# Unsplit fp32 operands for the value sums and the global rows of a windowed attention

## What was changed

v, its shifted copy, the transposed probabilities and those of the global rows are kept whole, as fp32, in one buffer each. ScalarE's copy out of PSUM is then all that is done to them; VectorE's subtractions for them go, with their semaphore, and TensorE waits for the copy. The sum with v is two plain fp32 matmuls instead of six fp32r passes, and the global rows are nine plain fp32 matmuls with 48 columns of weights instead of eighteen passes with 96. The copy into `vb` moves half the bytes. Scores and projections stay as they were. (`stage` is given back by ScalarE's read of v; counts of semaphores follow.)

```diff
-BY_ACT = [u for u in UNITS if u[:2] in ("sg", "up")]
+BY_ACT = [u for u in UNITS if u[:2] in ("sg", "up") or u[0] == "v"]
...
-        vp = [s0(f"vp{n}", [P, VT, 2 * HD], F32R) for n in "hl"]
-        vb = [s0(f"vb{n}", [P, NT, 2 * HD], F32R) for n in "hl"]
+        vp = s0("vp", [P, VT, 2 * HD])
+        vb = s0("vb", [P, NT, 2 * HD])
...
-        pgT = s0("pgT", [P, VT, 2, GR], F32R)
-        og = s0("og", [2 * GR, 2 * HD])
+        pgT = s0("pgT", [P, VT, GR])
+        og = s0("og", [GR, 2 * HD])
...
-        pT = [s0(f"pT{n}", [P, 2, 2 * P], F32R) for n in "hl"]
+        pT = s0("pT", [P, 2, 2 * P])
...
-                nc.scalar.activation(vp[0][:, a:b, :], src, ACT.Copy).then_inc(qkv_hi, 1)
+                nc.scalar.activation(vp[:, a:b, :], src, ACT.Copy).then_inc(stage_read_act, 1)
...
-                    nc.scalar.activation(pT[0][:, n % 2, :], ps_t[:, 0:2 * P], ACT.Copy).then_inc(pt_hi, 1)
+                    nc.scalar.activation(pT[:, n % 2, :], ps_t[:, 0:2 * P], ACT.Copy).then_inc(pt_copied, 1)
...
                 def transposed(n):
                     pe.wait_ge(p_norm, after(i, NS, n + 1))
-                    pe.wait_ge(pt_lo, after(i, NP, n))
+                    pe.wait_ge(pt_copied, after(i, NP, n))
...
-                    pe.wait_ge(pt_lo, after(i, NP, n + 1))
+                    pe.wait_ge(pt_copied, after(i, NP, n + 1))
...
                     o = ps_o[:, t * P:(t + 1) * P]
-                    three(o, [vp[m][:, t, hs] for m in range(2)], [pT[m][:, n % 2, 0:P] for m in range(2)],
-                          True, False)
-                    three(o, [vb[m][0:KB, t, hs] for m in range(2)],
-                          [pT[m][0:KB, n % 2, P:2 * P] for m in range(2)], False, True).then_inc(pv_done, 1)
+                    nc.tensor.matmul(o, vp[:, t, hs], pT[:, n % 2, 0:P], start=True, stop=False,
+                                     skip_group_check=True)
+                    nc.tensor.matmul(o, vb[0:KB, t, hs], pT[0:KB, n % 2, P:2 * P], start=False, stop=True,
+                                     skip_group_check=True).then_inc(pv_done, 1)
...
                 def global_values():
-                    pe.wait_ge(pt_lo, after(i, NP, NP))
+                    pe.wait_ge(pt_copied, after(i, NP, NP))
                     for t in range(VT):
-                        for n in range(2):
-                            ins = nc.tensor.matmul(ps_s[0:2 * GR, 0:2 * HD],
-                                                   pgT[:, t].rearrange("p n g -> p (n g)"), vp[n][:, t, :],
-                                                   start=t == 0 and n == 0, stop=t == VT - 1 and n == 1,
-                                                   skip_group_check=True)
+                        ins = nc.tensor.matmul(ps_s[0:GR, 0:2 * HD], pgT[:, t], vp[:, t, :],
+                                               start=t == 0, stop=t == VT - 1, skip_group_check=True)
...
-            def v_lo(i, v):
-                ...
-                V.tensor_tensor(vp[1][:, a:b, :], src, vp[0][:, a:b, :].bitcast(F32), ALU.subtract)\
-                    .then_inc(stage_read_dve, 1 + LATE if v == 3 and isinstance(i, int) else 1)
...
-                def probs_lo(n):
-                    dve.wait_ge(pt_hi, after(i, NP, n + 1))
-                    V.tensor_tensor(pT[1][:, n % 2, :], ps_t[:, 0:2 * P], pT[0][:, n % 2, :].bitcast(F32),
-                                    ALU.subtract).then_inc(pt_lo, 1)
...
                         if s == 4:
                             clip(j, 0)
-                        if s:
-                            probs_lo(NT * j + s - 1)
                     glu(j, 1, (1,))
                     clip(j, 1)
-                    probs_lo(NT * j + NT - 1)
...
-                    if j == 1:
-                        dve.wait_ge(pt_hi, after(i, NP, NP))
-                        V.tensor_tensor(pgT[:, :, 1, :], ps_t[:, 0:VT * GR].rearrange("p (t g) -> p t g", t=VT),
-                                        pgT[:, :, 0, :].bitcast(F32), ALU.subtract).then_inc(pt_lo, 1)
```

More of the change, by code:

```diff
@@ L60 @@
 NEXT = 6
+NEXT_V = 4
 LATE = 4
 NU = len(UNITS)
-BY_ACT = [u for u in UNITS if u[:2] in ("sg", "up")]
+BY_ACT = [u for u in UNITS if u[:2] in ("sg", "up") or u[0] == "v"]
 BY_DVE = [u for u in UNITS if u not in BY_ACT]
@@ L175, in build @@
         pg = s0("pg", [GR, TP])
-        pgT = s0("pgT", [P, VT, 2, GR], F32R)
-        og = s0("og", [2 * GR, 2 * HD])
-        og_sum = s0("og_sum", [2 * GR, 2, GLOBALS])
-        pT = [s0(f"pT{n}", [P, 2, 2 * P], F32R) for n in "hl"]
+        pgT = s0("pgT", [P, VT, GR])
+        og = s0("og", [GR, 2 * HD])
+        og_sum = s0("og_sum", [GR, 2, GLOBALS])
+        pT = s0("pT", [P, 2, 2 * P])
         oT = [s0(f"oT{n}", [P, 2, T], F32R) for n in "hl"]
@@ L281, in build @@
         stage_read_act = sem("stage_read_act")
-        qkv_hi = sem("qkv_hi")
         vb_ready = sem("vb_ready")
+        qk_hi = sem("qk_hi")
         scores_full = sem("scores_full")
@@ L292, in build @@
         pt_full = sem("pt_full")
-        pt_hi = sem("pt_hi")
-        pt_lo = sem("pt_lo")
+        pt_copied = sem("pt_copied")
         pv_done = sem("pv_done")
@@ L402, in _ @@
             with sp.Fori(0, PAIRS) as i:
-                sp.wait_ge(stage_read_dve, read_dve(i - 1, "v3"))
-                for n in range(2):
[L408 to L412, removed]
+                sp.wait_ge(stage_read_act, read_act(i - 1, "v3"))
+                sp.dma_start(vb[0:WIN - P, :, :], vp[0:WIN - P, 1:VT, :]).then_inc(vb_ready, 16)
+                sp.dma_start(vb[WIN - P:KB, :, :],
+                             vp[HALF:HALF + GLOBALS, 0:1, :].broadcast_to([GLOBALS, NT, 2 * HD]))\
+                    .then_inc(vb_ready, 16)
             sp.wait_ge(w_lo, after(PAIRS - 2, NW, 7))
@@ L474, in _ @@
             step(nc.gpsimd.memset(og_sum[:], 0.0))
[L475 to L478, removed]
+            step(nc.gpsimd.affine_select(out=og_sum[:], in_=og_sum[:], compare_op=ALU.not_equal, fill=1.0,
+                                         base=0, pattern=[[-HALF, 2], [-1, GLOBALS]], channel_multiplier=1))
             step(nc.gpsimd.memset(mask[:], 0.0))
@@ L568, in _ @@
         def _(act):
-            for s_, per in ((qkv_hi, 8 - NEXT), (exp_done, NS), (stage_read_act, NA), (pt_hi, NP), (tanh_done, 4),
+            for s_, per in ((exp_done, NS), (qk_hi, 2), (stage_read_act, NA - NEXT_V), (pt_copied, NP), (tanh_done, 4),
                             (h_hi, 6), (out_hi, 3), (w_hi, 4)):
@@ L598, in next_qkv, with copy_q @@
                 split_hi(i, n, qkv_pieces[n])
-            def q_hi(i, j):
+            def copy_q(i, j):
                 act.wait_ge(stage_full, full(i, f"q{j}"))
@@ L603, in q_hi, with copy_k @@
                 nc.scalar.activation(qT[0][:, HALF:HALF + T], stage_of(f"q{j}"), ACT.Copy, scale=-SCALE)\
-                    .then_inc(qkv_hi, 1)
-            def k_hi(i, j):
+                    .then_inc(qk_hi, 1)
+            def copy_k(i, j):
                 act.wait_ge(stage_full, full(i, f"k{j}"))
@@ L609, in k_hi, with copy_v @@
                     ins = nc.scalar.activation(dst, src, ACT.Copy)
-                ins.then_inc(qkv_hi, 1)
-            def v_hi(i, v):
+                ins.then_inc(qk_hi, 1)
+            def copy_v(i, v):
                 a, b = V_TILES[v]
@@ L628, in _ @@
             act.wait_ge(zeroed, 1)
-            q_hi(-1, 0)
-            k_hi(-1, 0)
+            copy_q(-1, 0)
+            copy_k(-1, 0)
             act.wait_ge(scT_full, 1)
@@ L633, in _ @@
             for v in range(4):
-                v_hi(-1, v)
+                copy_v(-1, v)
             def body(i, more):
@@ L664, in up @@
                     nc.scalar.activation(ff[:, 2], stage_of(f"up{c}{j}"), ACT.Identity,
-                                         bias=up_bias(c, j), scale=0.5).then_inc(stage_read_act, 1)
+                                         bias=up_bias(c, j), scale=0.5)\
+                        .then_inc(stage_read_act, 1 + NEXT_V if j == 1 and c == 1 and not more else 1)
                 def hidden_hi(j, c):
@@ L674, in hidden_hi, with copy_probs @@
                         nc.scalar.activation(hh[0][:, c, cols], ff[:, 2, cols], ACT.Copy).then_inc(h_hi, 1)
-                def probs_hi(n):
+                def copy_probs(n):
                     act.wait_ge(pt_full, after(i, NP, n + 1))
                     act.wait_ge(pv_done, after(i, NP, n - 1))
-                    nc.scalar.activation(pT[0][:, n % 2, :], ps_t[:, 0:2 * P], ACT.Copy).then_inc(pt_hi, 1)
+                    nc.scalar.activation(pT[:, n % 2, :], ps_t[:, 0:2 * P], ACT.Copy).then_inc(pt_copied, 1)
                 def head(j):
@@ L692, in head @@
                         if s:
-                            probs_hi(NT * j + s - 1)
+                            copy_probs(NT * j + s - 1)
                         if s == 6:
@@ L712, in head @@
                                 even_expert(i, {4: 0, 5: 1, 7: 2}[s])
-                    probs_hi(NT * j + NT - 1)
```

(60 more changed lines are left out.)

## The computation

```python
def _L0_attn_ref(hidden_states, Wq, Wk, Wv, Wo):
    q = (hidden_states @ Wq).reshape(bsz, q_len, NUM_HEADS, HEAD_DIM).transpose(0, 2, 1, 3)
    ...  # k and v in the same way
    mask = _sliding_mask(q_len, q_len)[None, None]   # |q - k| < 32, or q < 16, or k < 16
    scores = jnp.einsum('bhqd,bhkd->bhqk', q, k) * SCALING + mask
    attn = jax.nn.softmax(scores.astype(jnp.float32), axis=-1).astype(q.dtype)
    out = jnp.einsum('bhqk,bhkd->bhqd', attn, v)
    out = out.transpose(0, 2, 1, 3).reshape(bsz, q_len, NUM_HEADS * HEAD_DIM)
    return out @ Wo
...
xn = _layernorm(x, axis=-1)
x = x + _L0_attn_ref(xn, ...) + _L0_ffn_ref(xn, ...)   # 16 experts, top 4
xn = _layernorm(x, axis=-1)
x = x + _L1_attn_ref(xn, ...) + _L1_ffn_ref(xn, ...)   # recurrence; 16 routed experts
```

## Where the time went without the edit

| | |
|---|---|
| time, median of 3 runs | 973.5 us (972.07 to 976.13) |
| profiled execution: time from first to last instruction (its span) | 975.0 us |
| mean granted clock of TensorE | 0.961 |
| TensorE matmuls (PE) busy | 890.4 us, 91% |
| TensorE weight loads (PEld) busy | 778.2 us, 80% |
| VectorE (DVE) busy | 739.2 us, 76% |
| ScalarE (ACT) busy | 436.0 us, 45% |
| GpSimd (POOL) busy | 258.9 us, 27% |
| chain that ended last | PE 44%, issue 24%, DVE 18%, ACT 6% |

### One profiled run, no edit

One profiled execution on the slowest core, in us unless ns is written; L12 is line 12 of the kernel. 1 busy time (PEld: TensorE's weight loads), 2 busy tenths in 40 slices (PEclk: granted clock), 3 DMA queues, 4 the chain that ended last, 5 costly groups with the idle time before them and its releaser, 6 DMA issues.

```text
span 975.0 us, 17461 instructions
## 1 busy us (share of the span) xinstructions
PE 890.4 (91%) x5653; PEld 778.2 (80%) x5668; DVE 739.2 (76%) x1649; ACT 436.0 (45%) x929; POOL 258.9 (27%) x219
## 2 busy tenths in 40 slices
PE   4889899989998999899899989999998699888888
PEld 2678798879887988888798879888888677887877
DVE  4668858885888588778958885887688688777765
ACT  2345425552654356345525552654345254233331
POOL 6222403140314123223404140313110201243532
PEclk9989899989998999999999989999998989999999
DMA  4140130013101210320130012101300200113131
GB/s 148 39 88 11 66 55 32 11 65 54 43 0 65 54 43 13 81 57 11 64 54 32 11 65 54 43 0 42 77 2 1 78 11 1 45 45 89 44 89 44
DMA packets 25881, 44.49 MB, mean 46 GB/s; under 512 B 2912, under 2 KB 19696, under 8 KB 24832
## 3 DMA queue, kind: packets, MB, share of 16 engines
q1 hardware_dynamic: 19712, 23.20, 10.5%
q0 software_dynamic: 6144, 20.98, 6.3%
HBM read 32.63 MB, written 1.05 MB: 35 GB/s over the span
## 4 chain that ended last, share of the span: by engine, by line
PE 44%; issue 24%; DVE 18%; ACT 6%; POOL 4%; DMA 2%; DVEq 1%; ACTq 1%; SPq 0%; POOLq 0%
PE stage L877 11%; PE stage L879 10%; PE stage L878 10%; DVE pg L1484 3%; DVE ff L1502 3%; POOL edwl L559 3%; DVE sm L1458 2%; DVE pTl L1471 2%; PE ps_s L1073 2%; PE ps_o L878 2%; ACT ff L664 2%; ACT pr L644 2%; PE ps_o L879 1%; PE ps_t L1015 1%; PE ps_o L877 1%
## 5 line engine op out<-in xcount | busy, mean ns | idle before, releaser
L644 ACT ACTIVATE pr<-sm,nm 128x208 f32<-128x208 f32 x128 | 59.7, 466 | 192.6 <-DVE nm L1458 192.4
L877 PE MATMUL stage<-xTh,guwh 128*128 128x512 f32 x256 | 104.6, 409 | 3.7 <-DVE acc L1536 3.7
L500 POOL TENSOR_TENSOR guwl<-gu_raw,guwh 128x512 fp32r<-128x512 f32 x32 | 41.7, 1316 | 242.4 <-ACT guwh L585 242.3
L879 PE MATMUL stage<-xTh,guwl 128*128 128x512 f32 x256 | 101.6, 397 | 0.0
L878 PE MATMUL stage<-xTl,guwh 128*128 128x512 f32 x256 | 101.0, 395 | 0.0
L1536 DVE SCALAR_TENSOR_TENSOR acc<-stage,scores,acc 128x256 f32<-128x256 f32 x128 | 53.1, 477 | 39.6 <-PE stage L879 39.6
L514 POOL TENSOR_TENSOR hhl<-ff,hhh 128x1024 fp32r<-128x1024 f32 x16 | 38.3, 2391 | 162.7 <-ACT hhh L674 162.7
L1015 PE MATMUL ps_t<-ident,pr 128*128 128x128 f32 x256 | 50.8, 280 | 26.1 <-DVE pTl L1471 25.3
L877 PE MATMUL stage<-dnwh,hhh 128*128 128x256 f32 x256 | 74.2, 290 | 0.3
L1015 PEld LDWEIGHTS ps_t<-ident,pr 128*128 128x128 f32 x256 | 33.6, 142 | 50.5 <-DVE pTl L1471 34.1
L878 PE MATMUL stage<-dnwl,hhh 128*128 128x256 f32 x256 | 72.5, 283 | 0.0
(11 more groups left out here) (403 smaller groups left out, 3052.7 us busy)
## 6 DMA issues: line engine op xcount, KB each, us to landing
gu_raw<-in_L_ffn_gate_up_proj POOLq DMA_DIRECT2D x16, 512.0 KB, 3.7
dn_raw<-in_L_ffn_down_proj POOLq DMA_DIRECT2D x16, 256.0 KB, 3.7
vbh<-vph SPq DMA_DIRECT2D x8, 512.0 KB, 4.6
vbl<-vpl SPq DMA_DIRECT2D x8, 512.0 KB, 7.6
eg_raw<-in_L_ffn_w_gate SPq DMA_DIRECT2D x16, 176.0 KB
eg_raw<-in_L_ffn_w_up SPq DMA_DIRECT2D x16, 176.0 KB
ed_raw<-in_L_ffn_w_down SPq DMA_DIRECT2D x16, 176.0 KB
qkv_raw<-in_L_attn_Wq POOLq DMA_DIRECT2D x8, 256.0 KB, 2.9
```

The source lines that it names most:

```text
L500: nc.gpsimd.tensor_tensor(piece[1], piece[2], piece[0].bitcast(F32), ALU.subtract).then_inc(w_lo, 1)
L644: nc.scalar.activation(pr[:, n % 2, 0:KW], sm[:, n % 2, :], ACT.Exp, bias=nm[:, n % 2:n % 2 + 1], scale=-1.0, accum_out=rs[:, n % 2:n % 2 ...
L877: nc.tensor.matmul(out_, a[0], b[0], start=start, stop=False, skip_group_check=True)
L879: return nc.tensor.matmul(out_, a[1], b[0], start=False, stop=stop, skip_group_check=True)
```

## Measured

Change in run time: -6.5%.

The changed kernel takes 911.4 us (median of 4 runs, 908.18 to 913.76) where the kernel before takes 974.7 us (4 runs, 972.07 to 976.13): a ratio of 0.935, 95% interval 0.931 to 0.939. The profiled execution spans 906.5 us, and TensorE's mean granted clock went from 0.961 to 0.993.

A forecast was written before the change was run, and what follows sets the result against it. TensorE was taken to set the pace inside a head, VectorE at the end of a pair's second head. Passes 30, global rows -16, wait 18 and clock 10 sum to 42 us less: 932 us, range 908 to 953.

The forecast's parts named there:

- passes: Sum with v: four fp32 records replace six passes, 0.23 us less in each of 128 tiles, 30 us, nearly all on the path.
- global rows: Global rows of a pair: 9 matmuls become 18 records, 4.1 us against 2.15 us; eight pairs cost 16 us more.
- wait: TensorE's wait before the transposes at the end of a pair's second head: 18 us back of 25.3 us.
- clock: Granted clock, 0.89 over a pair's second head, was to fall more seldom: about 10 us less.
- the lighter load of VectorE: VectorE loses 0.42 us a tile, more than TensorE's 0.23 us, so TensorE stays the pace; no term in the sum.
- the subtractions for v: VectorE's subtractions for v leave a stretch that TensorE fills; counted as nothing.
- Inside a head TensorE sets the pace: Within one head of 28.5 us, TensorE is busy 28.02 us and VectorE 24.51 us, so TensorE was taken as the limit.
- The strongest rival: Sum with v: a 128-column fp32 record also takes 0.23 us, costing 28 us more; about 1000 us; slower given 0.06.

## Afterwards

### Why the prediction was right, and where its sum was off

The forecast was a gain of 42 us, to 932 us (908 to 953); measured are 911.4 us, a gain of 63 us. The direction, the range and the parts named (passes, global rows, wait, clock) held. The sum was too small: the wait and the clock were counted too low, and the lighter load of VectorE and the subtractions for v at nothing.

**The main cause** is that VectorE's subtractions between ScalarE's copy and TensorE went. With six passes and eighteen passes on TensorE as before, and only the subtractions gone (those for v and half of the copy of v among them), the kernel takes 920.5 us, a ratio of 0.946 where the whole change has 0.935. With the shorter TensorE program but the subtractions of the probabilities put back as dead work that TensorE waits for, it takes 974.7 us, a ratio of 1.000. The larger part comes with the wait: with those subtractions cut from 256 to 16 columns, but still waited for, the kernel takes 954.0 us, and 43 of the 63 us are gone. At the end of a second head TensorE's last transposes waited 1.5 to 3.2 us, in most pairs 3.1 us, for a subtraction that stood behind 3.49 us of the expert's gate in VectorE's queue, and after most of these waits the granted clock was low.

**The wait and the clock** were counted as 18 + 10 = 28 us, and this term was sized too low. The wait before the transposes went from 25.3 us to 1.5 us, so it gave 24 us. For the clock, take the kernel before from the global rows of one pair to those of the next, for the third and the fourth pair (the clock is the third number from the end):

```profile
217.30:309.10 91.80, 87.69 (x563) 76.90 (x563) 70.67 (x154) 44.27 (x96) 24.24 (x20) 0.96 0.16 43
309.10:398.30 89.20, 85.05 (x563) 75.01 (x563) 69.53 (x153) 43.74 (x96) 24.24 (x20) 1.00 0.17 44
```

Both hold a wait of 3.1 us, and the one after which the clock was low is 2.6 us longer. The clock fell after six of the eight waits, which makes some 16 us as an estimate. The mean clocks up to the last pair's global rows (0.92 over the first 125.5 us and 0.97 over the next 628.6 us, against 1.00 in the changed kernel) make about 29 us, as an estimate for a TensorE that is the limit throughout, with a low clock that belongs to v (below) among them. So the clock gave back 16 to 29 us where 10 us were counted.

A dead operation of 16 columns that TensorE waits for costs 43 to 48 us, with clock 0.969. The two belong together: in every second head that was shown with a low clock (0.91 before, 0.95 and 0.88 with dead work waited for) TensorE had stood still for 3.1 to 3.7 us near the end of it; without the wait the second head ran at 1.00. Two second heads with the same wait of 3.3 us took 35.60 us at 0.95 and 38.20 us at 0.88. Of the 43 us the trace puts 26 us on the wait (27.8 us against 1.5 us); the rest, clock and load, was not measured apart.

**"Inside a head TensorE sets the pace"**, taken from TensorE being busy 28.02 of 28.5 us, was the step that hid VectorE's part. With the dead subtractions waited for, the first head of a pair took 32.10 us with 177 matmul records, and in the kernel before 32.20 us with 193. With the old passes and no subtractions it took 31.30 us. So the subtractions held that head up by 0.9 us in the kernel before, and with them in place the shorter TensorE program bought nothing. A PE that looks busy is not at its peak (its records overlap). VectorE, busy for 27.20 of the 32.20 us, spent 2.9 us of the rest waiting for exponentials. So it was also wrong to count nothing for VectorE's lower load: dead work of the same price that nobody waits for costs 22 to 28 us on the changed kernel. The wait and the load together make 65 to 76 us if they are added, and 63 us when both were put back in one kernel: they overlap.

**The subtractions for v** were counted at nothing, as they leave a stretch that TensorE fills. Behind the first pair this held: the tail of the second pair, from its global rows to the next pair, takes 21.00 us before, and 21.10 us with the same passes and no subtractions. It did not hold ahead of the first pair's global rows, where the kernel before had two waits of TensorE that the changed one hasn't:

```profile
PE ps_o L877 <- DMA vbl<-vpl: 3.3, 1, 3.3
...
PE stage L877 <- DVE vpl L1406: 1.5, 1, 1.5
```

The first is for the transfer that fills the low part of the shifted copy. Right after it the granted clock was 0.50, and passes started 0.21 us apart instead of 0.117 us. Up to these global rows the kernel before took 125.50 us, and 117.10 us with v's subtractions left out and those of the probabilities in place. So some 8 us of the gain belong to v, by one execution of each kernel; v's part was not tried alone.

**The passes** were right in size: a tile follows another after 2.39 us, where it took 2.61 us between 197.10 and 199.71 us of the trace before, a gain of 0.22 us (forecast 0.23). With six passes and no subtractions it was 2.61 us too. But only 22 of the forecast 30 us reached the time (2.8 us in the two heads of a pair, between the two kernels without subtractions), and those only once the subtractions were gone.

**The global rows** cost 14 us (forecast 16): between the same two kernels the tail of a pair is 1.7 us longer, eight times. The Trainium skill, page "FP8 and Floating Point Precision", section "TensorE Precision Notes", says that true fp32 takes 4 passes through the array. The trace agrees: a product with 256 columns took two records that together last 4.08 / 9 = 0.45 us, against 2.15 / 18 = 0.12 us of an fp32r pass.

**The strongest rival**, that a 128-column record costs as much as one of 256 columns and the kernel comes to 1000 us, did not come: six passes of 0.117 us less the gain of 0.22 us leave 0.48 us for the four records of a tile, where 0.47 us were forecast and the rival had 0.92 us.

A change of order alone, with the last two subtractions of a head moved ahead of the expert's gate in the kernel before, took the wait at the transposes from 25.3 us to 1.9 us and left the time at 977.5 us. The wait had moved to the subtraction for the global rows (20.5 us) and to the low part of the hidden rows (15.0 us).

### What to carry to other kernels

An engine that is 98% busy in a stretch may still not set its pace alone: put the suspected engine's work back as dead work, once with a wait and once without, before you count a saving on the other. Where an in-order engine does a short step for TensorE between long ones, taking the step out of the chain is worth more than its time, and moving it is worth little if other products of the same queue are due just behind. A stall of some 3 us of TensorE mostly cost more than itself here, since the granted clock was low after six of the eight in the kernel before.

### What the runs showed of the hardware

At 128 columns an fp32r pass was no cheaper than at 256: six passes of 128 columns started 0.117 us apart (weights of 128 columns, new for each pass), the passes of 256 columns in the global rows 0.12 us (weights of 96 columns). Plain fp32 splits into two records whose price does go with the columns: 0.45 us for 256, and for the two products of a tile (128 columns each) 0.22 us less than six fp32r passes. That leaves 0.24 us for a product of 128 columns, where three passes took 0.35 us. A product of the global rows was two passes before, 0.24 us, since high and low part of the probabilities stood side by side in the weights; three would be 0.36 us, as an estimate. So the same change of type was a gain at 128 columns and a loss at 256.

A subtraction on VectorE with both operands in SBUF took 0.42 us (median) alone and 1.30 to 2.52 us beside GpSimd's subtractions (31 of 128); with one operand in PSUM it stayed between 0.407 and 0.426 us at the same places of the queue, 38 of 128 of them beside GpSimd's subtractions. The Trainium skill, page "SBUF — State Buffer", section "Who interferes with whom", says that a VectorE instruction with two SBUF inputs contends with a GpSimd instruction that reads SBUF, and one with at most one SBUF input (outside the 2-port modes) doesn't; the runs agree. The expert's gate, which reads two operands in SBUF, shows the same in the kernel before (ns, min/median/max):

```profile
L1502 DVE SCALAR_TENSOR_TENSOR ff<-ff x64: 674/689/3492, 62.8 to 749.7; 128x512 f32<-128x512 f32 x64
```

The 50 of them that no subtraction of GpSimd overlaps took 0.67 to 0.69 us, the 14 that one overlaps 1.42 to 3.49 us. So the 3.49 us behind which TensorE's subtraction stood lie beside GpSimd's work; moving that work away, another way to shorten the wait, was not tried.
